# Transformer block on eight cores: longer lead of the score steps, another order within a step, and gates transposed on TensorE

**Profile.** One profiled execution on the slowest core, in us unless ns is written; L12 is line 12 of the kernel. 1 busy time (PEld: TensorE's weight loads), 2 busy tenths in 40 slices (PEclk: granted clock), 3 DMA queues, 4 the chain that ended last, 5 costly groups with the idle time before them and its releaser, 6 DMA issues.

```text
span 241.0 us, 4347 instructions; the slowest of 8 cores (237.3 to 241.0 us)
## 1 busy us (share of the span) xinstructions
PE 180.0 (75%) x1426; PEld 100.2 (42%) x1426; DVE 150.3 (62%) x305; ACT 135.4 (56%) x285; POOL 95.6 (40%) x186
## 2 busy tenths in 40 slices
PE   6499459587699795959598779892039999915995
PEld 2252113122223231312223137792039988803993
DVE  2788719477768494857667346990047785208995
ACT  2277029477667494857577449556004898710880
POOL 7298882837745738482602001010023210004530
PEclk9999959889958798997979799999555998865998
DMA  5998313142340300000000000100340010053001
GB/s 109 303 331 254 86 17 99 45 142 53 83 131 0 92 0 3 0 0 3 2 3 0 0 4 0 1 3 4 41 131 0 4 1 1 0 75 102 0 1 44
DMA packets 22142, 13.07 MB, mean 54 GB/s; under 512 B 13992, under 2 KB 18152, under 8 KB 22120
## 3 DMA queue, kind: packets, MB, share of 16 engines
q1 hardware_dynamic: 21832, 12.80, 21.6%
q10 hardware_dynamic: 288, 0.00, 0.1%
HBM read 10.72 MB, written 2.05 MB: 53 GB/s over the span
## 4 chain that ended last, share of the span: by engine, by line
DMA 26%; PE 22%; DVE 14%; issue 12%; POOL 10%; SPq 8%; ACT 6%; ACTq 0%; DVEq 0%; POOLq 0%
DMA gate_in<-gates_scr 8%; DMA stacks<-mparts 8%; DVE halfmax L742 8%; DMA gates_scr<-gates 7%; PE o_ps L1098 6%; SPq L370 6%; POOL negmax L504 4%; ACT probs L619 4%; DMA picks_in<-picks 3%; PE ring L1082 3%; PE slot L1066 3%; PE ring L1181 2%; PE ring L1183 1%; DVE gated L941 1%; PE ring L1184 1%
## 5 line engine op out<-in xcount | busy, mean ns | idle before, releaser
L742 DVE TENSOR_REDUCE halfmax<-slot 128x2 f32<-128x1024 f32 x64 | 74.8, 1219 | 34.2 <-PE slot L1066 34.2
L619 ACT ACTIVATE probs<-ring 128x512 f32<-128x512 f32 x128 | 69.8, 596 | 46.3 <-PE ring L1082 45.5
L1098 PE MATMUL o_ps<-probs,vst 128*32 128x256 f32 x512 | 47.0, 445 | 3.8 <-ACT probs L619 3.5
L631 ACT ACTIVATE hid<-slot,given 128x256 f32<-128x256 f32 (+1 forms) x68 | 32.5, 516 | 25.0 <-PE slot L1142 24.7
L1082 PE MATMUL ring<-stacks 64*128 64x256 bf16 x256 | 27.9, 300 | 23.8 <-DMA stacks<-mparts 23.8
L918 DVE TENSOR_TENSOR hid_low<-hid,hid_high 128x256 fp32r<-128x256 f32 (+1 forms) x68 | 36.7, 562 | 10.1 <-ACT hid_high L634 9.9
L1181 PE MATMUL ring<-hid_high,w_high 128*128 128x256 f32 (+1 forms) x68 | 23.8, 349 | 22.8 <-DVE hid_low L918 22.7
L528 POOL TENSOR_TENSOR acc<-acc,gated 128x256 f32<-128x256 f32 (+1 forms) x11 | 10.6, 964 | 56.2 <-DVE gated L941 56.2
L504 POOL TENSOR_SCALAR negmax<-halfmax 128x1 f32<-128x1 f32 x64 | 17.1, 288 | 34.7 <-DVE halfmax L742 34.7
L1082 PEld LDWEIGHTS ring<-stacks 64*128 64x128 bf16 x256 | 13.9, 101 | 34.3 <-issue 29.1
L1066 PE MATMUL slot<-stacks 64*128 64x512 bf16 x128 | 27.6, 428 | 0.0
(11 more groups left out here) (145 smaller groups left out, 237.9 us busy)
## 6 DMA issues: line engine op xcount, KB each, us to landing
w_raw<-w SPq DMA_DIRECT2D x20, 256.0 KB, 5.7
stacks<-scr SPq DMA_DIRECT2D x12, 144.0 KB
gate_in<-gates_scr SPq DMA_DIRECT2D x2, 640.0 KB, 10.4
stacks<-mparts SPq DMA_DIRECT2D x62, 0.5 KB, 2.0
picks_in<-picks SPq DMA_DIRECT2D x1, 768.0 KB, 8.1
gate_in<-gates_scr SPq DMA_DIRECT2D x2, 384.0 KB, 10.0
scr<-k_parts SPq DMA_DIRECT2D x1, 576.0 KB, 4.1
x_res<-x SPq DMA_DIRECT2D x2, 256.0 KB, 4.1
```

The costliest lines, as they stand in the source:

```text
L619: held(A(probs[:, u % PROBS_RING, 2 * d + a, :], ring[m % 3][:, :], ACT.Exp, scale=SCALE), s2_full, m + 1).then_inc(exp_done, 1)
L631: held(A(hid[:, n % 2, k, 0:size], up_ps[k][:, 0:size], ACT.Gelu, bias=column("b1", e * HCH + k)), up_full, HCH * n + k + 1).then_inc(gelu ...
L742: held(V.tensor_reduce(halfmax[:, u % MAX_RING, :, tile, of_keys], slots[n % SLOTS][:, :, :], AX.X, ALU.max, negate=True), s1_full, n + 1) ...
L1098: last = mm(o_ps[VCOLS * h:VCOLS * (h + 1), 0:QUERIES], vst[:, c, head, :], probs[:, u % PROBS_RING, c // 2 * 2 + a, at], start=(c == 0), ...
```

**Old kernel.**

| what | value |
|---|---|
| time before, median of 3 | 244.55 us (243.78 to 245.18) |
| the profiled execution | 242.57 us |
| its span on the slowest core (core 2) | 241.0 us |
| spans of the 8 cores | 237.3 to 241.0 us |
| TensorE matmul busy | 180.0 us (75%) |
| VectorE busy | 150.3 us (62%) |
| ScalarE busy | 135.4 us (56%) |
| GpSimd busy | 95.6 us (40%) |
| maxima of one step (L742, VectorE), 64 times | 1219 ns each |
| exp of one head of a step (L619, ScalarE), 128 times | 596 ns each |
| gate store and gate load in the chain that ended last | 7% and 8% of the span |

**Computes.**

```python
x = x + attention(layernorm(x))
    # q, k, v = xn @ W + b, 16 heads; w = softmax(q k^T / sqrt(8)); y = w v
x = x + ffn(layernorm(x))
    # scores = sigmoid(u @ centroids); gpk, i_topk = top_k(scores, 2)
    # gk = gpk / scores.sum(-1)
    # each expert: gelu(rmsnorm(u) @ W1 + b1) @ W2 + b2
    # u + sum of shared experts + sum of gk * routed experts
```

**Change tried.** LEAD goes from 7 to 9. In a step, the shifted products of both heads now come ahead of the scores of step s + LEAD, and their four products go head by head where they alternated between the heads. The gates of each group are transposed on TensorE into a PSUM bank, copied by ScalarE into a new SBUF tile, and stored from there as whole rows; the scattered store from the token-major tile is gone.

```diff
-LEAD = 7
+LEAD = 9
...
-TURN_AT, SCORE_AT = 4, 5
+TURN_AT, SCORE_AT, GATES_AT = 4, 5, (1, 9)
...
+        gT = sb("gT", [E_ROUTED * GTILES, GROUPS, P], F32)
...
+        gates_places = (bank[6], misc)
...
             for g in range(GROUPS):
-                sp.wait_ge(gates_ready, g + 1)
-                with nc.allow_non_contiguous_dma(reason="a gate of each token"):
-                    sp.dma_start(gates_scr[g, :, :].rearrange("r p -> p r"), gates[:, g, :, :].rearrange("p e t -> p (e t)")
-                                 ).then_inc(gates_out, 16)
+                sp.wait_ge(gT_ready, g + 1)
+                sp.dma_start(gates_scr[g, :, :], gT[:, g, :]).then_inc(gates_out, 16)
                 sp.wait_ge(gates_out, 16 * (g + 1))
...
+                if n in GATES_AT:
+                    g = GATES_AT.index(n)
+                    held(nc.scalar.copy(gT[:, g, :], gates_places[g][0:E_ROUTED * GTILES, 0:P]), gt_full, g + 1).then_inc(gT_ready, 1)
...
-                for i in range(2):
-                    for a in range(2):
+                for a in range(2):
+                    for i in range(2):
                         m = 2 * s + a
...
             for s in range(STEPS * UNITS):
+                shifted(s)
                 if s + LEAD < STEPS * UNITS:
                     scores(s + LEAD)
                 elif s in TURNED_AT:
                     turned_item(TURNED_AT[s])
-                shifted(s)
...
+            def turn_gates(g):
+                pe.wait_ge(gates_ready, g + 1)
+                turn(gates_places[g][0:E_ROUTED * GTILES, 0:P], gates[:, g, :, :].rearrange("p e t -> p (e t)"), ident[:]
+                     ).then_inc(gt_full, 1)
...
+                if n - 1 == GATES_AT[0] + 1:
+                    pe.wait_ge(gT_ready, 1)
                 down(n - 1)
+                if n in GATES_AT:
+                    turn_gates(GATES_AT.index(n))
```

More of the change, by code:

```diff
@@ L337, in transformer_block @@
         gates_ready = sem("gates_ready")
+        gt_full = sem("gt_full")
+        gT_ready = sem("gT_ready")
         gates_out = sem("gates_out")
```

**Predicted.** Two separate waits were taken to bound the kernel, TensorE's for the maxima as rows and VectorE's for the gates: 244.5 - 16 (lead) - 20 (gates) = 208.5 us, predicted as 209 us, range 199 to 221.

**Outcome.** Faster: a run takes 16.2% less time than it did.

The changed kernel takes 204.62 us (median of 4 runs, 204.25 to 205.11) beside 244.17 us for the kernel before (243.63 to 245.18). The ratio is 0.838, 95% interval 0.833 to 0.842. The forecast was 209 us, range 199 to 221.

A forecast was written before the change was run, and what follows sets the result against it.

The forecast's parts named there:

- the lead: Attention: 1.69 us a step falls to 1.4 on some 55 steady steps, 55 x 0.3 = 16 us less.
- the gates: Behind attention: whole-row stores move both gate loads about 10 us earlier each, so VectorE's two waits give 20 us.
- the loop: Attention: wait for rows plus TensorE's work to the next scores, 8.0 us for five steps before, 7.5 for six after.
- the count of steps: Attention: the gain of 0.3 us a step was counted on some 55 steady steps of the 64.
- The step time behind the waits: Attention: 1.25 us a step from 7.5 us over six steps, taken as 1.4 after GpSimd and non-alternating products.
- stretches at half clock: TensorE: the 23.8 us of waits for rows mostly go, and with them the half-clock stretches behind them.
- both waits: VectorE's two waits for gates, 14.9 and 11.2 us, 26.1 together; both take the whole shift, 20 us.
- the handing over: Gates: turn, copy and whole-row store take about 3 and 5.5 us, where scattered stores took about 12.7 and 15.91.
- The other side: Strongest slower case: TensorE waits for the third pair's stack, split row halves slow steps; 262 us; slower by over 0.5%: 0.02.
- split row halves: Attention, in the slower case: head-by-head products slow every step by 0.6 us, 38 us lost against 20 won.

**Why the time fell, and where the forecast was right and wrong.**

The change makes the kernel 39.6 us faster, 244.2 to 204.6 us, for two causes that act apart. In a later measurement, where the kernel before took 248.9 us, the longer lead alone (LEAD 9 for 7, nothing else) took 229.0 us, 19.9 less, and the gates turned on TensorE alone took 221.2 us, 27.8 less. The sum would be 201.2 us; lead and gates together, with the old order of a step, took 202.1 us (on another chip, where the kernel before took 248.5 us). The new order is no part of the gain: alone it made the kernel 13.7 us slower (262.6 us), and with lead and gates in place the kernel that has it took 204.6 us beside the 202.1, a difference of which it stays open whether it is the order's. Two terms of the forecast's sum were mis-sized in opposite directions, the lead by 3.2 us too large and the gates by 4.9 us too small, so that the total came nearer than its parts; that is luck.

**The lead: right in mechanism, too large by 3 us.** The forecast saw a loop: the maxima of a unit take about 5.5 us to come back as rows, TensorE stands still until they do, and only the scores issued behind the wait let VectorE go on. With two more steps between the scores and the shifted products, it said, the loop no longer binds, and attention loses 16 us; between the two profiles it lost 12.8 us (108.4 to 95.6 us). TensorE's waits for rows fell from 23.8 to 6.8 us, and what was left of them lies early: the last rows that hold up the chain of the kernel after take 3.4 us to land from 73.26 us on, while the DMA queue still carries weights. With the longer lead alone, in a later measurement, attention took 92.0 us with waits of 2.3 us, where a kernel with the old lead took 112.2 us beside it. The same division, of the round trip by the steps it spans, also gave the size of what the new order does alone: 14 us more were expected, 13.7 came.

The term that failed is the count of steps. The forecast counted on some 55 steady steps; here are the last 36 of the 64, first in the kernel before and then after (source view of the shifted products, four for a step, with first and last start):

```profile
L1082 PE MATMUL ring<-stacks x144: 266/269/418, 80.0 to 141.4; 64*128 64x256 bf16 x144
L1087 PE MATMUL ring<-stacks x144: 288/302/305, 76.8 to 128.6; 64*128 64x256 bf16 x144
```

These 36 steps took 61.4 us and now take 51.8 us, 1.71 and 1.44 us each, close to the forecast's 1.69 and 1.4; that is 9.6 us. The first 28 steps took 47.0 us and now take 43.8 us, and gave only 3.2 us.

**The step time behind the waits: near, for another reason.** The forecast took 1.25 us a step from the loop and 1.4 with an allowance for GpSimd and for products that no longer alternate. The steps between two waits take 1.30 us. The products were not the reason: with alternating products the kernel took 204.3 us, the same. No run changed GpSimd's work. In the stretch from 85 to 95 us, at a granted clock of 0.81, TensorE is busy for 9.65 of 10 us, VectorE for 9.05 and ScalarE for 8.17, so it is TensorE that sets the 1.30 us. In the kernel before, a step of the same work took 1.11 us while the granted clock was 1.00 (98 to 104 us); in the kernel after, the granted clock is 0.81 in the same kind of stretch:

```profile
75.00:85.00 10.00, 8.49 (x92) 2.50 (x92) 7.88 (x7) 7.34 (x15) 6.74 (x16) 0.81 0.22 54
95.00:105.00 10.00, 9.45 (x103) 2.83 (x101) 8.82 (x8) 8.07 (x16) 7.37 (x17) 0.81 0.07 2
```

```profile
84.37 0.73 PE L1103 MATMUL o_ps<-probs,vst 128*32 128x256 f32 x8
85.04 0.44 PE L1087 MATMUL ring<-stacks 64*128 64x256 bf16 x4
85.30 0.44 PE L1071 MATMUL slot<-stacks 64*128 64x512 bf16 x2
85.67 0.73 PE L1103 MATMUL o_ps<-probs,vst 128*32 128x256 f32 x8
```

The first fence is the view by windows of the kernel after (window, its length, then busy us and count of TensorE, its weight loads, VectorE, ScalarE and GpSimd, then granted clock, DMA share, GB/s), the second its timeline of TensorE: from one weighing to the next 85.67 - 84.37 = 1.30 us. Over attention the mean granted clock went from 0.86 to 0.79. What that costs is seen in the kernel with longer lead, turned gates and the old order of a step, where cores of one execution had different clocks in the same stretch. Two weighings in a row on core 0, at 1.00, and on core 2, at 0.81:

```profile
85.73 0.64 PE L1103 MATMUL o_ps<-probs,vst 128*32 128x256 f32 x8
...
86.84 0.64 PE L1103 MATMUL o_ps<-probs,vst 128*32 128x256 f32 x8
```

```profile
84.04 0.74 PE L1103 MATMUL o_ps<-probs,vst 128*32 128x256 f32 x8
...
85.34 0.73 PE L1103 MATMUL o_ps<-probs,vst 128*32 128x256 f32 x8
```

The step is 1.11 us at 1.00 and 1.30 us at 0.81. It grows by a factor of 1.17, less than 1.00 / 0.81 = 1.23; at 1.00 VectorE is busy for 9.46 and ScalarE for 9.10 of 10 us as well, and which engine sets the 1.11 us is not shown. Attention took 85.2 to 88.1 us on the four cores with 1.00 there and 91.4 to 94.4 us on the four with 0.81. So a part of the removed waiting is paid back where the clock is low. That removing the waits brings the low clock is not shown: the four cores with 1.00 in that stretch waited only 4.8 to 7.6 us for rows. The forecast had counted on stretches at half clock to go with the waits, and in attention they went, but it had no term for a clock below full speed.

**The gates: right that they bind, the term too small by 5 us.** The forecast said that a turn, a copy and a store of whole rows in place of the scattered store would move each load about 10 us earlier and that both waits would take the whole shift, 20 us. It got the handing over right: from the last operation on the gates to the issue of the load it took 2.5 us in the first group (140.32 to 142.82) and 5.6 us in the second (167.59 to 173.17), where 3 and 5.5 were expected. The step that failed is that the loads stay 12.3 and 7.2 us long. They became 3.8 to 5.1 us long (3.8 to 7.0 us over all cores), so nothing was left of the 26.1 us that VectorE waited, and the part of the kernel behind attention lost 24.9 us, from 99.6 to 74.7. In the run with only the gates turned, the loads took 4.3 to 5.6 us as well, with lead and order as they were; so they had been slow because of the scattered stores. The trace before shows what goes with a slow load. Its view by windows of core 2, whose load was issued at 165.13:

```profile
165.00:170.00 5.00, 0.51 (x5) 0.31 (x3) 0.00 (x0) 2.77 (x8) 0.00 (x0) 0.93 0.05 9
170.00:175.00 5.00, 0.00 (x0) 0.00 (x0) 0.00 (x0) 0.00 (x0) 0.00 (x0) 0.50 0.45 53
175.00:178.00 3.00, 0.00 (x0) 0.00 (x0) 0.10 (x1) 0.00 (x0) 0.00 (x0) 0.50 0.87 246
```

and the queue of SyncE on core 3 of the same execution:

```profile
154.41 0.39 SPq L428 DMA_DIRECT2D gates_scr<-gates  x1
172.41 0.95 SPq L437 DMA_DIRECT2D gate_in<-gates_scr  x2
```

Core 3 issued its load as soon as its own store had landed, at 172.3. Until then core 2's load moved 9 and then 16 GB/s, and from 175 us on 246 GB/s. The pairs of cores 0 and 1, 2 and 3, 4 and 5, 6 and 7 all show it: the core whose store lands late has a short load (cores 0, 3, 5, 7: 4.8 to 7.5 us), its partner a long one (cores 1, 2, 4, 6: 6.8 to 12.9 us), and both loads land within 1.8 us of each other. The stores of all cores together do not explain it. Core 4, whose partner's store landed at 170.4, had a faster load from then on, while the stores of cores 0 and 3 were under way until 172.0 and 172.3 (times from each core's own start):

```profile
169.00:170.40 1.40, 0.00 (x0) 0.00 (x0) 0.00 (x0) 1.40 (x6) 0.00 (x0) 0.50 0.08 12
171.00:172.00 1.00, 0.00 (x0) 0.00 (x0) 0.00 (x0) 0.09 (x1) 0.00 (x0) 0.50 0.66 181
```

That the neighbour's store is the cause is read from these traces; no run changed the store of one core alone. The Trainium skill says in "DMA: Bandwidth & Descriptors", Specifications, that transfers below 512 bytes make the DMA engines read, modify and write; no run here shows that step, only the 13 to 19 us that 2048 elements of 4 bytes took.

**The other side.** The forecast's strongest way to a slower kernel, a stall at the start for the third pair's stack and split row halves that cost 0.6 us a step, did not come. The first shifted product starts at 33.0 us in both profiles, and giving the products their alternation back left the time as it was (204.3 us). No row had shown the 0.6 us.

**What to carry to other kernels.**

Where an engine that works in order waits for something its own earlier output has to bring about, divide the round trip by the number of steps that lie between the wait and the next work issued behind it, and compare that with the step time; here one place in the order counted like one step of lead (13.7 us lost with it, 14 expected), so a lead and an order have to be judged together. Transpose a small result on chip before it is stored if the other layout would store it element by element: here the cost was not only the store itself but also slow loads beside it. When waiting is removed from TensorE, do not take the step time from a stretch at full clock alone: the same step took 1.11 us at 1.00 and 1.30 us at 0.81.

**What the runs showed of the hardware.**

- The granted clock is not the same for equal work. In the kernel with the old order, lead and gates, the clock from 85 to 95 us was 1.00 (2.4 GHz) on some cores and 0.81, between the levels of 1.2 and 2.4 GHz, on others of the same execution (view by windows, all cores; cores 0, 1, 2 and 3 in this order):

```profile
85.00:95.00 10.00, 9.43 (x120) 3.27 (x112) 9.46 (x9) 9.10 (x19) 8.72 (x19) 1.00 0.07 1
...
85.00:95.00 10.00, 8.76 (x112) 3.12 (x109) 8.51 (x8) 8.44 (x17) 7.96 (x18) 1.00 0.07 2
...
85.00:95.00 10.00, 9.64 (x108) 3.36 (x108) 9.00 (x9) 8.15 (x17) 7.85 (x19) 0.81 0.06 2
...
85.00:95.00 10.00, 9.64 (x108) 3.22 (x106) 9.07 (x8) 8.31 (x16) 7.48 (x17) 0.81 0.06 0
```

  Cores 4 and 5 had 1.00, cores 6 and 7 had 0.81. The Trainium skill, "TensorE: Matmul & The Clock Gate", Seeing it yourself, tells of a limiter for the peak current that takes a whole die to 13/16, 0.8125, of the clock. The level agrees with the 0.81 here; that it is a whole die does not, since in this execution it fell on one pair of cores in each die, and the measurement decides. In the first measurement all eight cores of the changed kernel had 0.834 to 0.840 as their mean in the profiled execution; in two others one pair of cores had 0.96 to 0.98.
- One core's scattered store of 2048 elements of 4 bytes, issued beside the same store on seven other cores, took 13 to 19 us to land. While one was under way, the partner core's load of the gates moved 9 to 20 GB/s, and later it reached 246 to 349 GB/s; no run changed the store of one core alone.
- The kernel before took 244.2 us in the first measurement and 248.9 and 248.5 us in the two later groups, the changed one 204.6 us both times it was measured. The kernel before had mean granted clocks of 0.85 to 0.87 in the profiled execution of the first measurement and down to 0.75 on some cores later. The gain was 39.6 us in the first and 43.9 us in the last; that the clock makes the difference is not shown.
